# Layer norms in halves, each tile normalised by one custom DVE operation, and magnitude sums on DVE

## The edit

Every norm is done in two halves of two tiles: statistics, POOL's deviation and the normalised tiles each have a step for each half. All four tiles are normalised on DVE by `tensor_tensor_reduce`, which subtracts the mean and multiplies by rstd; the shift is gone. The two magnitude sums go from ACT to DVE. PE waits for the high parts first and for the low parts only at the matmuls that read them. Some steps of attention B and of the down projection are split into more steps, attention B's normalised tiles lie where those of the other norms do, a wait after the last preparation step falls away, and the order strings are new for all engines.

```diff
-NORM = dict(bn=4, mv=4, ve=1, rstd=1, shift=1, xn=2, xna=2, xt=2, xh=2, xl=2)
+NORM = dict(bn=4, mv=4, ve=2, rstd=2, xn=4, xt=2, xh=2, xl=2)
...
 ORDER = { "pe": ...            # all five strings are new, for example
-        "0w110w1ww11011www0w00011101110000011101101010110w1010w11001110101101010w00001001011111011w011001"
+        "11w001100w10w1w0001w01ww001w0000111w011100w00w1011000101001100100w0100011000111w1110111101001000"
...
+                def deviations(L, label):                      # POOL
+                    for h in range(2):
+                        yield f"{label}{h}"
+                        two = slice(2 * h, 2 * h + 2)
...
+                        pool.wait_ge(s["mv"], due(L, "mv", 2 * h + 2))
+                        G.tensor_tensor(Q.ve[:, two], Q.mv[:, two, 1], epsc[:, two], ALU.add).then_inc(s["ve"], 1)
+                        pool.wait_ge(s["ve"], due(L, "ve", h + 1))
+                        G.tensor_tensor(Q.rstd[:, two], Q.ve[:, two], halfc[:, two], ALU.pow).then_inc(s["rstd"], 1)
...
-                    A.activation(f_tmp, f_stage[n], ACT.Abs, accum_out=small[:, n:n + 1]).then_inc(f_sum, 1)
...
-                def normed(L, xn):                             # ACT
-                    act.wait_ge(s["shift"], due(L, "shift", 1))
-                    for j in range(1, NT, 2):
-                        A.activation(xn[:, j, :], Q.x[:, j, :], ACT.Identity, bias=Q.shift[:, j:j + 1],
-                                     scale=Q.rstd[:, j:j + 1]).then_inc(s["xna"], 1)
...
+                for n in range(2):                             # DVE
+                    yield f"WF{n}"
+                    dve.wait_ge(f_in, 32)
+                    V.tensor_reduce(small[:, n:n + 1], f_stage[n], AX, ALU.add,
+                                    apply_absolute_value=True).then_inc(f_sum, 1)
...
-                    V.scalar_tensor_tensor(Q.shift[:, :], Q.mv[:, :, 0], -1.0, Q.rstd[:, :],
-                                           ALU.mult, ALU.mult).then_inc(s["shift"], 1)
-                    dve.wait_ge(s["shift"], due(L, "shift", 1))
-                    for j in range(0, NT, 2):
-                        V.tensor_scalar(xn[:, j, :], Q.x[:, j, :], Q.rstd[:, j:j + 1], Q.shift[:, j:j + 1],
-                                        ALU.mult, ALU.add).then_inc(s["xn"], 1)
+                def norm(L, label, ready):
+                    for h in range(2):
+                        yield f"{label}{h}"
+                        dve.wait_ge(*ready[h])
+                        for j in range(2 * h, 2 * h + 2):
+                            V.bn_stats(Q.stats[:, j, :], Q.x[:, j, :]).then_inc(s["bn"], 1)
+                        dve.wait_ge(s["bn"], due(L, "bn", 2 * h + 2))
+                        V.memset(Q.tick[:, :], 0.0)
+                        for j in range(2 * h, 2 * h + 2):
+                            V.bn_aggr(Q.mv[:, j, :], Q.stats[:, j, :]).then_inc(s["mv"], 1)
+                    for h in range(2):
+                        yield f"XN{h}"
+                        dve.wait_ge(s["rstd"], due(L, "rstd", h + 1))
+                        for j in range(2 * h, 2 * h + 2):
+                            V.tensor_tensor_reduce(Q.xn[:, j, :], Q.x[:, j, :], Q.mv[:, j, 0:1].broadcast_to([P, H]),
+                                                   Q.rstd[:, j:j + 1], 0.0, ALU.subtract, ALU.max,
+                                                   accum_out=Q.unused[:, j:j + 1]).then_inc(s["xn"], 1)
...
-                def project(L, job, mat, m):                   # PE; rows and ffn likewise
+                def project(L, job, mat, m, first):
...
+                        if first and a is Q.xlo:
+                            pe.wait_ge(s["xl"], due(L, "xl", KH))
                         for k in range(KH):
+                            if first and w is wh and a is Q.xh:
+                                pe.wait_ge(s["xh"], due(L, "xh", k + 1))
...
                 def weighted(g):                               # PE, attention B
                     into = take(L2, ("PV", g))
-                    pe.wait_ge(s["pexp"], due(L2, "pexp", 12 * (g + 1)))
-                    for kt in range(NT):
+                    for k, tiles in enumerate(S2_TILES):
+                        if k:
+                            yield f"PV{k}.{g}"
+                        pe.wait_ge(s["pexp"], due(L2, "pexp", 12 * g + 2 * k + 8))
+                        for kt in tiles:
```

More of the change, by code:

```diff
@@ L333, in sequence @@
             Q.rstd = own("rstd", [P, NT])
-            Q.shift = own("shift", [P, NT])
+            Q.unused = own("unused", [P, NT])
             Q.xh = own("xh", [P, KH, S], F16)
@@ L452, in chain @@
                     two = slice(2 * j, 2 * j + 2)
-                    sp.dma_start(Q.x[:, two, :], x_in[Q.c][:, two, :]).then_inc(s["xin"], 16)
+                    sp.dma_start(Q.x[:, two, :], x_in[Q.c][:, two, :]).then_inc(s[f"xin{j}"], 16)
                 def written(L, half, which):
@@ L556, in chain @@
                 s, L1, L2, am, t6 = Q.s, Q.L1, Q.L2, Q.am, Q.t6
[L558 to L563, removed]
+                def deviations(L, label):
+                    for h in range(2):
+                        yield f"{label}{h}"
+                        two = slice(2 * h, 2 * h + 2)
+                        if L is L1 and h == 0:
+                            pool.wait_ge(pool_const, 4)
+                        pool.wait_ge(s["mv"], due(L, "mv", 2 * h + 2))
+                        G.tensor_tensor(Q.ve[:, two], Q.mv[:, two, 1], epsc[:, two], ALU.add).then_inc(s["ve"], 1)
+                        pool.wait_ge(s["ve"], due(L, "ve", h + 1))
+                        G.tensor_tensor(Q.rstd[:, two], Q.ve[:, two], halfc[:, two], ALU.pow).then_inc(s["rstd"], 1)
                 def ffn(L):
-                    yield "FT"
-                    deviations(L)
+                    yield from deviations(L, "FT")
                     for j in range(2):
                         yield f"XB{j}"
+                        pool.wait_ge(s["xn"], due(L, "xn", 2 * j + 2))
                         if j == 0:
-                            pool.wait_ge(s["xn"], due(L, "xn", NT // 2))
-                            pool.wait_ge(s["xna"], due(L, "xna", NT // 2))
                             pool.wait_ge(c_in, 64)
@@ L585, in ffn @@
                         G.tensor_tensor(Q.hl[:, m, :], Q.hf[:, m % 2, :], Q.hh[:, m, :], ALU.subtract).then_inc(s["hl"], 1)
-                yield "T"
-                pool.wait_ge(pool_const, 4)
-                deviations(L1)
+                yield from deviations(L1, "T")
                 for q in range(4):
@@ L628, in chain @@
                 yield from ffn(Q.F1)
-                yield "T2"
-                deviations(L2)
+                yield from deviations(L2, "TB")
                 for q in range(4):
@@ L880, in link @@
                             ins.then_inc(ready, 1)
-                            dve.wait_ge(ready, steps[0])
+                            if steps[0] < (GATES if ready is gate_const else MEMS):
+                                dve.wait_ge(ready, steps[0])
                         dve.wait_ge(act_const, 2)
@@ L945, in chain, with added @@
                 s, L1, L2, am = Q.s, Q.L1, Q.L2, Q.am
[L947 to L956, removed]
-                    V.scalar_tensor_tensor(Q.shift[:, :], Q.mv[:, :, 0], -1.0, Q.rstd[:, :],
-                                           ALU.mult, ALU.mult).then_inc(s["shift"], 1)
-                    dve.wait_ge(s["shift"], due(L, "shift", 1))
-                    for j in range(0, NT, 2):
-                        V.tensor_scalar(xn[:, j, :], Q.x[:, j, :], Q.rstd[:, j:j + 1], Q.shift[:, j:j + 1],
-                                        ALU.mult, ALU.add).then_inc(s["xn"], 1)
+                def norm(L, label, ready):
[15 more added lines that the diff above has]
+                                                   accum_out=Q.unused[:, j:j + 1]).then_inc(s["xn"], 1)
+                def added(source):
+                    return [(s["xres"], due(source, "xres", h + 1)) for h in range(2)]
                 def low_parts(L):
@@ L976, in ffn @@
                 def ffn(L, source):
-                    yield "FT"
-                    dve.wait_ge(s["xres"], due(source, "xres", 2))
-                    yield from norm(L, Q.xn_late)
+                    yield from norm(L, "FT", added(source))
                     yield "FTT"
@@ L1022, in combine @@
                                         .broadcast_to([P, TERMS, QH, D]), ALU.mult).then_inc(s["t6"], 1)
-                yield "T"
-                dve.wait_ge(s["xin"], due(L1, "xin", 32))
-                yield from norm(L1, Q.xn_late)
+                yield from norm(L1, "T", [(s[f"xin{h}"], due(L1, f"xin{h}", 16)) for h in range(2)])
                 yield "TT"
@@ L1076, in chain @@
                 yield from ffn(Q.F1, L1)
-                yield "T2"
-                dve.wait_ge(s["xres"], due(Q.F1, "xres", 2))
```

(43 more changed lines are left out.)

61 lines of the change are left out of this document (28 added, 33 removed).

## The program it belongs to

```python
def _layernorm(x, axis=-1, eps=1e-05):
    m = jnp.mean(x, axis=axis, keepdims=True)
    v = jnp.var(x, axis=axis, keepdims=True)
    return (x - m) / jnp.sqrt(v + eps)

def _quantize(W):                      # inside the feed-forward block
    gamma = jnp.mean(jnp.abs(W))
    return jnp.clip(jnp.round(W / (gamma + EPS)), -1.0, 1.0)
...
x = x + attn_a(_layernorm(x), ...)     # x: [16, 512, 256], 16 heads of 16
x = x + ffn(_layernorm(x), W1, b1, W2, b2)
x = x + attn_b(_layernorm(x), ...)
x = x + ffn(_layernorm(x), W1, b1, W2, b2)
```

## Baseline

| what | before |
|---|---|
| time, median of 3 runs | 300.11 us (299.61 to 300.58) |
| the profiled execution's own time | 299.11 us |
| its span | 297.1 us (cores: 294.0 to 297.1) |
| busy: PE, DVE, ACT, POOL | 234.2, 193.1, 191.5, 125.7 us |
| busy from 24 to 40 us: PE, DVE, ACT | 12.27, 11.01, 15.87 us |
| busy from 160 to 220 us: PE, DVE, ACT | 44.13, 54.70, 31.17 us |
| one magnitude sum on ACT, 128x2048 | 1.894 us and 0.187 us of accumulator read |
| one tile normalised on DVE, 128x256 | 409 ns median |

### Its profile

The page is one execution under the profiler, slowest core; times in us unless marked ns, Lnnn a source line. Parts: engine busy times, 40 slices in busy tenths (PEclk is TensorE's granted clock), DMA queues, the critical chain, the costliest instruction groups (busy, mean ns, idle before and its releaser), DMA issues. The chain is left out here.

```text
span 297.1 us, 6700 instructions; the slowest of 8 cores (294.0 to 297.1 us)
## 1 busy us (share of the span) xinstructions
PE 234.2 (79%) x2562; PEld 146.2 (49%) x2562; DVE 193.1 (65%) x600; ACT 191.5 (64%) x379; POOL 125.7 (42%) x140
## 2 busy tenths in 40 slices
PE   0399576989798698979958755688787999697995
PEld 0344355777676546734742321232334456453684
DVE  2687554477977764662777899997976433765222
ACT  2599998997934357379434633374859877557950
POOL 6313348996963757568951830000000000427430
PEclk9999799899959689999985995557999999999999
DMA  6894265840000000000365384000000000000003
GB/s 182 249 250 127 74 185 172 279 151 2 2 2 4 4 0 2 0 0 2 106 164 145 106 212 125 4 3 1 3 3 2 6 1 2 2 0 1 2 28 114
DMA packets 14967, 20.17 MB, mean 68 GB/s; under 512 B 2072, under 2 KB 12632, under 8 KB 14936
## 3 DMA queue, kind: packets, MB, share of 16 engines
q1 hardware_dynamic: 13848, 18.70, 21.7%
q10 hardware_dynamic: 1088, 1.05, 1.0%
HBM read 13.32 MB, written 6.29 MB: 66 GB/s over the span
## 5 line engine op out<-in xcount | busy, mean ns | idle before, releaser
L1103 DVE CUSTOM_DVE_ANT_0 bank<-bank,mask_qk 128x128 f32<-128x128 f32 (+3 forms) x128 | 58.3, 522 | 9.4 <-PE bank L1307 9.3
L833 ACT ACTIVATE place<-bank 128x512 f32<-128x512 f32 (+1 forms) x96 | 42.8, 540 | 14.6 <-PE bank L1324 14.4
L561 POOL TENSOR_TENSOR ve<-mv,epsc 128x4 f32<-128x4 f32 x8 | 2.0, 246 | 98.1 <-DVE mv L953 98.1
L626 POOL TENSOR_TENSOR place<-place 128x512 f16<-128x512 f32 x32 | 39.0, 1250 | 5.6 <-ACT place L783 5.6
L585 POOL TENSOR_TENSOR place<-place 128x512 f16<-128x512 f32 x22 | 27.0, 1230 | 17.2 <-ACT place L722 17.1
L1231 PE MATMUL bank<-w2q,place 128*128 128x256 f16 x256 | 29.3, 273 | 1.1 <-DVE place L988 1.1
L1307 PE MATMUL bank<-kst,qst 48*128 48x384 f16 (+3 forms) x128 | 20.2, 376 | 11.9 <-DVE mxs L1103 9.2
L1172 PE MATMUL bank<-ident,place 128*128 128x128 f32 x64 | 11.8, 350 | 21.8 <-DVE place L961 21.8
L720 ACT ACTIVATE place<-bank,b1c 128x512 f32<-128x512 f32 x32 | 22.1, 690 | 10.0 <-PE bank L1216 7.1
L1231 PEld LDWEIGHTS bank<-w2q,place 128*128 128x128 f16 x256 | 24.9, 98 | 5.4 <-DVE place L988 1.7
L776 ACT ACTIVATE place<-bank 128x512 f32<-128x512 f32 x32 | 17.7, 605 | 7.9 <-PE bank L1254 6.5
(11 more groups left out here) (157 smaller groups left out, 533.6 us busy)
## 6 DMA issues: line engine op xcount, KB each, us to landing
by_row<-place SPq DMA_DIRECT2D x16, 128.0 KB, 4.5
qst<-by_row SPq DMA_DIRECT2D x4, 512.0 KB, 3.8
kst<-by_row SPq DMA_DIRECT2D x8, 256.0 KB, 5.1
by_dim<-place SPq DMA_DIRECT2D x8, 256.0 KB, 2.7
qst<-by_dim SPq DMA_DIRECT2D x8, 192.0 KB, 3.6
kst<-by_dim SPq DMA_DIRECT2D x8, 192.0 KB, 4.2
x<-x SPq DMA_DIRECT2D x4, 256.0 KB, 4.0
f_stage<-w1t SPq DMA_DIRECT2D x1, 1024.0 KB, 10.5
```

The source lines that it names most:

```text
L626: G.tensor_tensor(Q.alp[:, n % 2, k, :], am[:, k, :], Q.ahp[:, n % 2, k, :], ALU.subtract).then_inc(s["al"], 1)
L833: A.activation(Q.pf[2 * (n % PAIR_SLOTS) + r][:, S2_COL[k]:S2_COL[k] + S2_W[k]], bank_of(L2, ("S2", n, k, r))[:, 0:S2_W[k]], ACT.Exp, scal ...
L1103: V.tensor_tensor_reduce(scores, scores, mask_qk[:, S - keys:S], 1.0, MASKED, ALU.add, ALU.max, Q.mxs[:, head * NT + i:head * NT + i + 1]) ...
```

## Forecast, written ahead of the run

It took PE, busy 79% of the span, as waiting for DVE at the eight layer norms, the last wholly on the end path. 300.1 - 2.3 - 1.2 - 2.0 + 1.0 = 295.6 us; predicted 295.8 us, 8 in 10 between 291.5 and 300.0.

## On the chip

Faster: a run takes 4.1% less time than it did.

| what | before | after |
|---|---|---|
| time, median of the runs on one chip | 300.35 us (4 runs) | 287.85 us (287.69 to 287.92, 4 runs) |
| ratio, 95% interval | | 0.9591 (0.9571 to 0.9611) |
| span of the profiled core | 297.1 us | 286.1 us (cores: 282.7 to 286.1) |
| busy: PE, DVE, ACT, POOL | 234.2, 193.1, 191.5, 125.7 us | 234.8, 203.5, 178.2, 132.6 us |

The ratio is that of the kernel after to the kernel before. Ratios here compare fast executions alone, while medians are over all of them; in the slow ones the cores of one die or both show a lower granted clock (near 0.83 here), and the time is some us longer.

A forecast was written before the change was run, and what follows sets the result against it.

The forecast's parts named there:

- The last norm and what follows: At the tail: halving 0.7 us, no shift 1.1 us, early up projection 1.3 us, less dearer DVE tiles; net about 2.3 us.
- The statistics of the first half: Last norm: halving lets two statistics and POOL's first half run ahead of the second residual, about 0.7 us saved.
- Dropping the shift: Last norm: the shift, 1.12 us on the path to the end, goes away, saving 1.1 us.
- The start on the high parts: Behind the last norm: the up projection starts on the high parts without waiting for the low parts, saving 1.3 us.
- The start, 1.2 us: At the start of the program, the same steps as at the last norm save about 1.2 us.
- The other norms: Norms partly hidden by the other sequence: 2 us gained together, of the 9.3 us that PE waits there.
- 1 us lost in the score stage: Score stage, where PE already waits 9.2 us for row maxima: DVE's extra norm work costs 1 us back.
- The magnitude sums: ACT, nearly full from 24 to 40 us, loses two sums; counted as nothing, since DVE takes them at about the same size.
- The custom operation's price: Each normalised tile costs DVE about 0.45 + 0.14 = 0.59 us, estimated from a 128x256 operation on PSUM.
- The rival of the prediction: DVE's extra 8 us of norms and 4 us of sums delay PE in full: about 309 us; slower had chance 0.11.

## Review

### Why the prediction was right in direction and wrong in size

The forecast was 295.8 us (its terms add up to 295.6 us), faster, with a range of 291.5 to 300.0 us; measured were 287.85 us, a ratio of 0.9591 (0.9571 to 0.9611). The direction was right, the size 4.5 us where 12.5 us were gained, and the time lies below the range.

**The main cause of the gain is the new order of steps together with the parts that it was made for.** With all the parts of the change but the old order the kernel took 0.9898 of the time before (0.9807 to 0.9989), so the parts alone are worth 3.1 us. With the new order as well, its finer steps included, it takes 0.9591, 9.2 us less. The order without the parts is no gain either: with every part undone in it the kernel took 1.0255. That number includes ACT's tiles standing badly in it, so it says that the order needs the parts, and not exactly what it is worth without them.

**The step that failed** is the sum itself. It priced the named parts one by one in the stages as they lay, took the five new order strings as a mere carrier of them, and counted nothing for the magnitude sums that leave ACT. The runs showed 9.2 us for the order on top of the parts. Its terms, against the traces:

- *The last norm and what follows, 2.3 us.* From the first statistic of the last norm to the first matmul that uses it, 8.26 us became 7.03 us, so 1.2 us; over the whole end behind attention B's second residual, 41.9 us became 40.3 us. With all parts in the old order the end took 42.2 us (median of the cores), so this term too gave nothing without the order. Three of its pieces came out otherwise. The statistics of the first half were to run ahead of the second residual (0.7 us); they start at 255.00 us, behind that residual (254.39 us and 0.69 us long) as in the kernel before, and only the deviation of the second half is done 0.5 us sooner. Dropping the shift was to save its 1.1 us. But the shift is a short operation: in the kernel before, on all eight cores, 32 of 64 took 0.16 us, and the other 32 took 1.1 to 1.2 us, each beside an operation of POOL on 128x512, in the last norm a subtraction. That subtraction stands beside the first tile of the second half in the change, which took 1.37 us where 0.59 us had been forecast. The start on the high parts was to save 1.3 us; the up projection starts 0.40 us before the low parts are done (262.03 and 262.43 us).
- *The start, 1.2 us.* The first projection starts 1.3 us earlier on the slowest cores (16.2 to 14.9 us), 1.9 us by the medians of the cores. This term was about right.
- *The other norms, 2 us gained, and 1 us lost in the score stage.* The wait of PE for normalised tiles at the later norms fell from 9.3 to 4.0 us, but in the old order it stayed at 9.2 us with all parts in place: without the order that wait does not shrink. The loss did not come; PE waited 7.4 us for the row maxima instead of 9.2 us.
- *The magnitude sums, nothing.* This was the worst single term. ACT was busy for 15.87 of the 16 us from 24 to 40 us, while DVE had 5 us free, and the trace before showed both. In the new order the sums back on ACT cost 4.4 us (0.9739; attention A 4.5 us longer). The wait of PE that grows is the one for low halves that POOL makes from what ACT has evicted, from 2.3 to 6.1 us. DVE does the sums later, near 43 and 51 us, with 2.27 us each. "At about the same size" compared the durations of the operation on the two engines, and not how full they were. In the old order the same move gave 0.9971, which is not told apart from nothing, so this term too depended on the order.
- *The custom operation's price, 0.59 us a tile.* It was bounded by an operation on PSUM. Measured, one such tile follows the other every 0.41 us (starts at 9.39, 9.79 and 10.20 us), with 0.48 us for the operation and 0.08 us for its accumulator read, which overlap. A tensor_scalar with the same arithmetic in its place left the time where it was (0.9581), so the form of the operation does not matter here.

**Where the order worked.** Attention A, from the first projection to the first residual, took 75.5 us before (median of the cores), 73.4 us with the parts in the old order, and 68.2 us with both. PE was idle for 12.0, 11.5 and 8.3 us of it. The rest of the difference is busy time, with 38 fewer matmuls placed ahead of that residual than before and, on the slowest cores, a granted clock of 0.98 instead of 0.90; how it divides between the two was not measured. The middle, up to attention B's second residual, kept its length of 159.7, 159.9 and 159.0 us, but with 31 more matmuls in it, and PE's idle time in it fell from 30.3 to 28.7 and 25.8 us. At the end it went from 5.3 to 5.0 and 2.7 us. So the order worked in every stage, and no single one has most of the gain. The halved norms carry the later stages: with the norms whole again in the new order, 9.5 us are lost, none of them in attention A.

One piece of the order could be named, and it too works only with the rest. Chain 1's buffers hold the staged weights. In the new order chain 0 leads and its queries are loaded at 28.2 us instead of 33.8 us; with chain 1 leading in the new order the kernel is 4.6 us slower (0.9743), and attention A takes 74.8 us instead of 68.2 us. In the old order the same exchange gave nothing (0.9984, and 0.9870 against 0.9898 with all parts): the load went out 7.3 and 4.4 us earlier, but the first product of attention A came no earlier (46.36 us instead of 44.76 us, and 43.81 us instead of 43.27 us).

The losses when one thing is undone in the new order, 4.4 us for the sums, 9.5 us for the halves and 4.6 us for the leading chain, add up to 18.5 us, more than the whole gain of 12.5 us, while all parts together gave 1.0% in the old order and the leading chain nothing that can be measured. So these costs overlap: two changes that undo the same stretch are both charged with it. In attention A the sums and the leading chain each bring back most of what was gained (4.5 and 6.6 of 7.3 us). Which steps of the new order carry the remainder was not tried, and stays open. So does PE's start on the high parts, which was never undone alone.

The rival of the prediction, 309 us by DVE's extra work, did not come: DVE did get 10.4 us more to do, but PE's two largest waits for it fell, for normalised tiles from 21.8 to 13.6 us and for row maxima from 9.2 to 7.4 us.

### What to carry to other kernels

Where engines run fixed, interleaved programs, a changed order is a term of the forecast, and can be the largest: set the width of the range by the idle time of the bounding engine that an order could reach (62.9 us here, of which 11.6 us went), and not by the price of the parts. Work that leaves an engine that is full for a whole stage is to be priced by the wait it removes behind that engine, even if the operation takes as long elsewhere. And a part that was retimed together with its order is to be measured on both sides, undone in the new order and done in the old: the same move measured 4.4 us in the one and 0.9 us, within noise, in the other. Before a short operation is priced by its duration on the path, compare it with its other executions: the shift of 0.16 us took 1.1 us because of what stood beside it, and dropping it did not remove that.

### What the runs showed of the hardware

An operation of DVE on SBUF can be stretched by an operation of POOL beside it. The custom operation of 0.48 us took 1.37 us from 258.18 us on, and POOL's subtraction on 128x512 ran from 258.12 to 259.27 us. Over all eight cores 48 of the 256 custom operations took more than 0.6 us, and in each of these cases an operation of POOL on 128x512 had begun before and was still running. In 16 more cases one began 0.16 us after the custom operation, which took its usual time, and none was stretched by POOL's 128x2 operations alone. The Trainium skill, GPSIMD Engine Reference, section Specifications, says that POOL's interfaces to SBUF are shared with VectorE and names DVE instructions in a two-port mode or with two SBUF inputs as those that contend; the trace agrees for the custom operation, which reads the tile and the broadcast mean (1492 ns at the longest). The tensor_scalar in its place was stretched as often, 48 of 256, to 1364 ns on the slowest core; in which mode it ran, no run here shows.

The accumulator read behind the custom operation took 0.08 us on a 128x256 tile in SBUF and 0.14 us behind the same kind of operation on PSUM in attention B (82 and 136 ns on average), and did not delay the next operation's start.

The Trainium skill, VectorE: DVE Perf Modes, in its rules for kernel authors, advises to minimise the count of operations rather than semaphores. Here the custom operation with its accumulator read, an extra instruction on DVE for each of 32 tiles, did not show in the ratio, 0.9591 against 0.9581 for the tensor_scalar without one; the end of the kernel was 0.4 us shorter without (39.9 and 40.3 us).
